# A new order for every engine and 76 dummy matmuls in place of 196 in a fused tokenizer, attention and expert kernel

## The edit

`ORDER` is replaced; nothing else is. Each engine has the same instructions as before in another order, apart from the dummies: 18 groups with 76 matmuls stand in place of 39 groups with 196. The banks that `plan` hands out follow from the new string. The 8 wide matmuls of zeros ahead of the first transfer (line 827) stay.

```diff
--- before.py
+++ after.py
@@ -102,29 +102,28 @@
          "w_out": ["w_x2"], "w_ft": ["w_fT"], "w_route": ["w_top"], "early": ["silu", "gate"], "hidden": ["silu", "gate"]}
 
 ORDER = """
-    keep.0.12 tap.0 a_stats.0 prep_qk.0 tap2.0 tok_copy.0 tap.1 keep.1.4 tok_turn.0 tap2.1 tok_place.0 keep.2.4 wvo.0 tok_turn.1 a_turn.0 prep_mask.0 a_rstd.0
-    keep.3.8 tok_copy.1 keep.4.12 a_qk.0 keep.5.8 bb.0 a_kr.0 a_norm.0 a_turn.1 wvo_copy.0 cen.0 tok_place.1 prep_id.0 keep.6.4 a_qk.1 keep.7.4 a_bias.0
-    prep_ln1.0 a_xT.0 a_turn.2 a_stats.1 a_rstd.1 keep.8.4 a_kv.0 a_square.0 keep.9.4 a_stats.2 a_qk.2 keep.10.4 a_norm.1 a_kv.1 keep.11.4 a_turnq.0 a_rstd.2
-    a_r.0 a_norm.2 scale.0 a_xT.1 keep.12.4 scale.1 a_fourth.0 a_n2.0 scale.2 bb_copy.0 a_r.1 keep.13.4 scale.3 a_r.2 a_n2.1 a_kr.1 keep.14.4 a_bias.1 scale.4
-    a_square.1 high.0 a_kv.2 keep.15.8 high.1 keep.16.4 kv_out.0 a_n2.2 a_turnq.1 a_xT.2 scale.5 a_fourth.1 a_rq.0 keep.17.4 b_mix.0 keep.18.4 a_turnq.2
-    kv_sum.0 b_mix.1 kv_end.0 a_q2.0 prep_ffn.0 keep.19.4 b_h1.0 b_turn.0 a_square.2 b_mix.2 high.2 b_hl.0 b_stats.0 a_fourth.2 a_kr.2 b_rq.0 a_rq.1 b_turn.1
-    a_rq.2 kv_rsqrt.0 a_end.0 keep.20.4 b_h1.1 high.3 b_hl.1 a_end.1 a_end.2 b_projk.0 b_stats.1 b_projq.0 b_h1.2 b_rr.0 keep.21.4 b_hqT.0 b_hl.2 b_turn.2
-    b_hT.0 b_rqc.0 keep.22.4 b_projk.1 b_hT.1 b_rr.1 b_rq.1 keep.23.4 b_hqT.1 keep.24.4 a_q2.1 a_bias.2 b_projk.2 b_projq.1 b_turnq.0 b_qs.0 a_q2.2 b_rr.2
-    keep.25.4 b_stats.2 b_hT.2 b_ropek.0 b_qs.1 b_turnk.0 b_rqc.1 b_ropek.1 b_va.0 keep.26.4 low.0 b_turnk.1 b_rq.2 b_putq.0 keep.27.4 low.1 b_va.1 max.0.0
-    b_putk.0 b_hqT.2 b_ropek.2 b_rqc.2 b_projq.2 row_max.0.0 max.1.0 b_putk.1 row_max.1.0 max.2.0 b_turnq.1 b_turnk.2 row_max.2.0 max.3.0 b_tab.0 max.4.0 b_va.2
-    b_qs.2 max.4.1 b_putq.1 row_turn.0 keep.28.4 b_turnq.2 b_putk.2 row_split.0 max.5.0 max.5.1 row_max.3.0 score.0.0 row_max.4.0 row_max.4.1 row_max.5.0
-    row_max.5.1 low.2 score.0.1 max.6.0 max.6.1 b_tab.1 score.0.2 weigh.0.0 b_ropeq.0 high.4 b_tab.2 row_put.0 row_split.1 weigh.0.1 b_putq.2 exp.0.0 row_turn.1
-    max.7.0 row_max.6.0 exp.0.1 keep.29.4 exp.0.2 row_max.6.1 own_rs.0 b_ropeq.1 row_max.7.0 max.7.1 keep.30.4 row_put.1 score.1.0 exp.1.0 score.1.1 max.8.0
-    row_max.7.1 score.1.2 max.8.1 b_ropeq.2 exp.1.1 row_max.8.0 score.1.3 score.1.4 exp.1.2 row_max.8.1 score.1.5 exp.1.3 max.8.2 weigh.0.2 row_max.8.2
-    weigh.1.0 weigh.1.1 scale.6 weigh.1.2 exp.1.4 weigh.1.3 weigh.1.4 low.3 exp.1.5 row_split.2 weigh.1.5 high.5 row_turn.2 w_out.0 keep.31.4 score.2.0
-    score.2.1 y_copy.0 row_put.2 high.6 keep.32.4 score.2.2 score.2.3 y_copy.1 score.2.4 exp.2.0 score.2.5 keep.33.4 exp.2.1 exp.2.2 score.2.6 low.4 own_d.0
-    keep.34.4 scale.7 score.2.7 w_out.1 exp.2.3 score.2.8 low.5 weigh.2.0 weigh.2.1 exp.2.4 exp.2.5 w_rs.0 weigh.2.2 w_x2.0 weigh.2.3 weigh.2.4 weigh.2.5
-    weigh.2.6 exp.2.6 w_x2.1 weigh.2.7 w_norm.0 weigh.2.8 exp.2.7 w_ft.0 w_out.2 keep.35.4 exp.2.8 w_norm.1 w_rs.1 w_route.0 y_copy.2 w_x2.2 w_fT.0 w_ft.1
-    high.7 keep.36.12 w_fT.1 w_rs.2 keep.37.4 w_route.1 keep.38.4 early.0 w_ft.2 w_top.0 w_fT.2 silu.0 early.1 w_norm.2 hidden.0 w_top.1 early.2 w_best.0
-    w_route.2 gate.0 r_init.0 hidden.1 silu.1 hidden.2 low.6 r_init.1 hidden.3 low.7 silu.2 gate.1 silu.3 hidden.4 w_top.2 gate.2 w_exp.0 hidden.5 gate.3 silu.4
-    hidden.6 hidden.7 gate.4 silu.5 combine.0 combine.1 w_exp.1 gate.5 combine.2 w_best.1 combine.3 silu.6 silu.7 combine.4 hidden.8 r_init.2 w_exp.2 w_best.2
-    gate.6 hidden.9 gate.7 silu.8 weight.0 silu.9 combine.5 combine.6 gate.8 weight.1 hidden.10 gate.9 combine.7 add.0 silu.10 combine.8 hidden.11 gate.10
-    combine.9 weight.2 keep.39.4 gate.11 weight.3 combine.10 add.1 combine.11 silu.11 add.2 weight2.0
+    prep_id.0 a_kr.0 tap.0 tap2.0 prep_mask.0 tap.1 tok_turn.0 a_kr.1 a_stats.0 tap2.1 prep_qk.0 wvo.0 tok_copy.0 tok_place.0 tok_turn.1 prep_ln1.0 a_turn.0
+    keep.0.8 a_rstd.0 a_norm.0 tok_copy.1 tok_place.1 wvo_copy.0 a_stats.1 a_stats.2 a_q2.0 a_norm.1 a_norm.2 a_qk.0 a_bias.0 keep.1.1 a_r.0 a_n2.0 cen.0 bb.0
+    a_kr.2 a_xT.0 a_rstd.1 scale.0 scale.1 a_r.1 a_bias.1 a_bias.2 a_rstd.2 a_turn.1 a_turn.2 keep.2.3 a_qk.1 a_kv.0 scale.2 scale.3 scale.4 a_square.0 keep.3.4
+    scale.5 keep.4.4 keep.5.4 bb_copy.0 a_fourth.0 a_r.2 a_xT.1 a_xT.2 a_qk.2 a_n2.1 a_square.1 a_kv.1 keep.6.5 high.0 keep.7.5 a_turnq.0 a_fourth.1 a_kv.2
+    keep.8.6 a_n2.2 a_rq.0 kv_sum.0 kv_out.0 a_turnq.1 keep.9.3 b_mix.0 b_mix.1 a_square.2 a_q2.1 a_q2.2 a_turnq.2 kv_end.0 a_fourth.2 b_tab.0 b_tab.1 high.1
+    prep_ffn.0 b_turn.0 keep.10.9 b_h1.0 b_hl.0 high.2 b_mix.2 b_turn.1 a_end.0 a_rq.1 b_h1.1 kv_rsqrt.0 a_rq.2 a_end.1 a_end.2 b_rq.0 b_stats.0 b_hl.1
+    b_stats.1 b_h1.2 b_hqT.0 b_rqc.0 b_projk.0 b_hqT.1 b_ropeq.0 b_tab.2 b_projq.0 b_projq.1 b_ropeq.1 b_rr.0 b_rq.1 b_hT.0 b_hT.1 b_rr.1 b_qs.0 b_turn.2
+    keep.11.7 b_projk.1 b_hl.2 b_rr.2 b_projk.2 b_hT.2 b_qs.1 keep.12.2 b_turnk.0 b_stats.2 b_turnq.0 b_projq.2 b_putk.0 b_putq.0 b_turnk.1 b_ropek.0 b_rqc.1
+    b_hqT.2 b_rq.2 max.0.0 b_putk.1 b_ropek.1 b_ropek.2 b_rqc.2 high.3 max.1.0 row_max.0.0 max.2.0 b_turnq.1 b_va.0 row_max.1.0 b_turnk.2 b_qs.2 row_max.2.0
+    b_va.1 b_ropeq.2 b_putq.1 keep.13.2 high.4 own_rs.0 max.3.0 max.4.0 max.4.1 row_split.0 b_putk.2 row_turn.0 own_d.0 b_va.2 max.5.0 b_turnq.2 low.0
+    row_max.3.0 low.1 low.2 row_put.0 max.5.1 r_init.0 low.3 b_putq.2 row_max.4.0 row_max.4.1 row_max.5.0 score.0.0 score.0.1 score.0.2 max.6.0 row_max.5.1
+    max.6.1 exp.0.0 exp.0.1 exp.0.2 row_split.1 weigh.0.0 weigh.0.1 weigh.0.2 low.4 low.5 row_turn.1 max.7.0 max.7.1 y_copy.0 row_put.1 max.8.0 score.1.0
+    score.1.1 score.1.2 row_max.6.0 row_max.6.1 score.1.3 max.8.1 row_max.7.0 row_max.7.1 max.8.2 exp.1.0 score.1.4 score.1.5 exp.1.1 exp.1.2 row_max.8.0
+    exp.1.3 exp.1.4 exp.1.5 row_max.8.1 row_max.8.2 weigh.1.0 weigh.1.1 weigh.1.2 low.6 weigh.1.3 weigh.1.4 weigh.1.5 row_turn.2 w_out.0 r_init.1 row_split.2
+    high.5 high.6 score.2.0 row_put.2 score.2.1 score.2.2 score.2.3 low.7 y_copy.1 scale.6 exp.2.0 score.2.4 score.2.5 score.2.6 score.2.7 w_x2.0 exp.2.1
+    scale.7 exp.2.2 score.2.8 w_out.1 weigh.2.0 weigh.2.1 weigh.2.2 weigh.2.3 weigh.2.4 weigh.2.5 weigh.2.6 weigh.2.7 weigh.2.8 w_x2.1 keep.14.1 w_norm.0
+    w_norm.1 w_out.2 exp.2.3 exp.2.4 exp.2.5 exp.2.6 exp.2.7 exp.2.8 keep.15.4 w_rs.0 w_x2.2 w_rs.1 y_copy.2 w_ft.0 w_ft.1 w_route.0 early.0 w_top.0 early.1
+    w_norm.2 keep.16.6 w_route.1 w_ft.2 high.7 w_fT.0 w_fT.1 w_rs.2 w_top.1 early.2 w_fT.2 r_init.2 w_best.0 hidden.0 hidden.1 hidden.2 hidden.3 silu.0 silu.1
+    keep.17.2 silu.2 gate.0 gate.1 silu.3 w_exp.0 w_exp.1 hidden.4 hidden.5 hidden.6 silu.4 silu.5 gate.2 gate.3 gate.4 gate.5 w_route.2 w_top.2 hidden.7
+    hidden.8 w_best.1 w_exp.2 w_best.2 hidden.9 silu.6 silu.7 silu.8 silu.9 combine.0 combine.1 combine.2 gate.6 combine.3 combine.4 weight.0 gate.7 gate.8
+    hidden.10 combine.5 combine.6 combine.7 combine.8 add.0 weight.1 gate.9 gate.10 weight.2 hidden.11 combine.9 combine.10 gate.11 weight.3 add.1 add.2 silu.10
+    silu.11 weight2.0 combine.11
 """
 
 
```

## The program it belongs to

```python
h = tok(x, W)                       # patches of 16 along T, rfft, real and imaginary parts @ W.T
h = concatenate([h, txt], axis=1)   # 9 tiles of 128 tokens, 64 channels
h = h + attn(layernorm(h))          # q, k centred, squared, normalised; (v + q2 @ (k2.T @ v) / sqrt(N)) @ W_out + b_out
h = h + ffn(layernorm(h))           # the lines below

def ffn(x):
    h = rmsnorm(x, ln1_w)
    q, k, v = rope(h @ wq.T), rope(h @ wk.T), h @ wv.T       # 4 heads, 2 key heads, 16 wide
    att = softmax(causal(q @ k.T / sqrt(16)))
    x = x + (att @ v) @ wo.T
    flat = rmsnorm(x, ln2_w)
    probs = softmax(flat @ router_w.T); top 2 of 8, renormalised
    for e in range(8):
        out += weights[:, e] * ((silu(flat @ w1[e].T) * (flat @ w3[e].T)) @ w2[e].T)
    return x + out
```

## The kernel as it stood

| | before |
|---|---|
| time, median of 3 runs | 93.82 us (87.52 to 108.04) |
| the profiled execution, span of its slowest core | 86.1 us |
| spans of the eight cores | 83.6 to 86.1 us |
| TensorE matmul busy | 78.6 us (91%), 773 instructions |
| VectorE busy | 53.8 us (63%) |
| ScalarE busy | 42.1 us (49%) |
| GpSimd busy | 35.0 us (41%) |
| dummy matmuls, line 850 | 196 |

### Profiler output for the unedited kernel

The page is one execution under the profiler, slowest core; times in us unless marked ns, Lnnn a source line. Parts: engine busy times, 40 slices in busy tenths (PEclk is TensorE's granted clock), DMA queues, the critical chain, the costliest instruction groups (busy, mean ns, idle before and its releaser), DMA issues.

```text
span 86.1 us, 2132 instructions; the slowest of 8 cores (83.6 to 86.1 us)
## 1 busy us (share of the span) xinstructions
PE 78.6 (91%) x773; PEld 64.0 (74%) x773; DVE 53.8 (63%) x247; ACT 42.1 (49%) x105; POOL 35.0 (41%) x68
## 2 busy tenths in 40 slices
PE   3967899998999999999998999999997999999950
PEld 1336655664979898989996767778766999999940
DVE  0002100039999693899999999933567599999550
ACT  3200000116587756756475596969962598233200
POOL 7960000000020939815857909045014875105820
PEclk9999999999999999999999999999999999999999
DMA  1799999998332000000100000000000000000001
GB/s 21 103 356 291 307 309 314 200 203 198 84 126 113 4 0 0 0 0 0 35 7 0 8 0 8 16 19 0 0 4 8 0 0 0 8 0 0 0 0 34
DMA packets 2074, 5.97 MB, mean 69 GB/s; under 512 B 1088, under 2 KB 1184, under 8 KB 1680
## 3 DMA queue, kind: packets, MB, share of 16 engines
q1 hardware_dynamic: 2064, 5.84, 25.6%
HBM read 5.61 MB, written 0.07 MB: 66 GB/s over the span
## 4 chain that ended last, share of the span: by engine, by line
PE 64%; DVE 13%; ACT 6%; DMA 5%; POOL 5%; issue 3%; POOLq 1%; SPq 1%; DVEq 0%
PE bank L850 14%; PE bank L882 8%; PE bank L1052 6%; DMA Wt<-in_w_tok 5%; PE bank L1035 4%; PE bank L1016 4%; POOL R L429 3%; PE bank L833 3%; PE bank L919 3%; PE bank L975 2%; PE bank L930 2%; PE bank L932 2%; PE bank L1082 2%; ACT SI L555 2%; DVE HH L790 2%
## 5 line engine op out<-in xcount | busy, mean ns | idle before, releaser
L850 PE MATMUL bank<-zeros 128*128 128x128 bf16 x196 | 17.3, 226 | 0.8 <-DVE G L565 0.8
L850 PEld LDWEIGHTS bank<-zeros 128*128 128x128 bf16 x196 | 12.5, 101 | 2.9 <-issue 1.4
L369 POOL TENSOR_TENSOR K2R<-QK,st 128x192 f32<-128x192 f32 x3 | 1.5, 506 | 19.8 <-DVE st L641 19.7
L882 PE MATMUL bank<-X,G 128*64 128x256 f32 x64 | 9.2, 453 | 0.0
L616 DVE BATCH_NORM_STATS2 BN<-H 128x6 f32<-128x64 f32 x18 | 2.8, 209 | 9.8 <-ACT H L461 9.8
L357 POOL TENSOR_TENSOR WL<-WR,WH 128x341 fp32r<-128x341 f32 x8 | 7.2, 908 | 3.8 <-ACT WH L453 3.8
L534 ACT ACTIVATE PR<-bank,bias 128x384 f32<-128x384 f32 (+2 forms) x18 | 8.0, 530 | 1.0 <-PE bank L1035 0.9
L555 ACT ACTIVATE SI<-bank,bias 114x288 f32<-114x288 f32 (+1 forms) x12 | 5.7, 502 | 5.5 <-PE bank L1082 5.4
L1082 PE MATMUL bank<-FT,WH 128*114 128x288 f32 (+5 forms) x30 | 8.1, 302 | 0.1
L882 PEld LDWEIGHTS bank<-X,G 128*64 128x64 f32 x64 | 5.2, 164 | 3.5 <-issue 2.1
L1125 PE MATMUL bank<-W,HH 114*96 114x64 f32 (+2 forms) x78 | 7.8, 252 | 0.0
(11 more groups left out here) (177 smaller groups left out, 184.8 us busy)
## 6 DMA issues: line engine op xcount, KB each, us to landing
X<-in_x SPq DMA_DIRECT2D x2, 1088.0 KB, 9.1
WR<-in_w_exp SPq DMA_DIRECT2D x2, 682.2 KB, 17.7
W<-in_w SPq DMA_DIRECT2D x1, 684.0 KB
cst<-in_consts SPq DMA_DIRECT2D x1, 452.0 KB, 11.8
small<-in_w_small SPq DMA_DIRECT2D x1, 403.0 KB, 14.4
Wt<-in_w_tok SPq DMA_DIRECT2D x1, 315.0 KB
HO<-H SPq DMA_DIRECT2D x3, 24.0 KB, 2.4
DO<-D SPq DMA_DIRECT2D x3, 24.0 KB, 1.8
```

The source lines that it names most:

```text
L850: pe.matmul(unread[:, 0:P], zeros[:, 0:P], zeros[:, 0:P], start=True, stop=True)
L882: ins = pe.matmul(dst[C * h:C * h + C, 0:half * NPATCH], G[:, i, :], X[:, b, q, half * h:half * h + half, j:j + NPATCH], start=(i == 0), s ...
```

## Expected

The prediction took TensorE's own queue, dummies included, to bound the kernel. From the 86.1 us span it took 3.4 us for dummies and 0.4 us at the tail, giving 82.3 us of span; it forecast 84.3 us, range 81.0 to 90.0 us.

## On the chip

Run time went up by 5.0%.

| | before | after |
|---|---|---|
| time, median of all runs | 93.82 us (87.52 to 108.04) | 92.23 us (91.81 to 105.13) |
| ratio of after to before | | 1.0497 (95% interval 1.0419 to 1.0575) |
| profiled execution, span of its slowest core | 86.1 us | 90.5 us |
| spans of the eight cores | 83.6 to 86.1 us | 88.7 to 90.5 us |
| mean granted TensorE clock of a core | 0.977 to 1.000 | 0.866 to 0.901 |

The change made the kernel 5% slower. The medians do not show it, because in some executions of either kernel one die runs at a lower clock than the other and takes longer; the ratio, and every time of a kernel in the rest of this text, leaves these executions out, so that some kernels have only one time (the lowest are 87.52 us before and 91.81 us after).

The account below looks back on a forecast made before the run.

Parts of the forecast that it names:

- The dummies are part of the list, and half of their 6.8 us is gain: TensorE's queue, mostly 22 to 60 us: removing 120 dummies at 57 ns frees 6.8 us, half returning as idle, 3.4 us gained.
- The clock could fall in a short dependent stage: 5 us doubled, 89 us: Short dependent stages: fewer dummies halve the clock, 5 us of matmul work doubles, time near 89 us; slower by over 2%: 0.12.
- Operations are unchanged, so only waits and dummies count: Whole span: the sum took off only 3.4 us for dummies and 0.4 us at the tail, with no term for longer instructions.
- The first weighting starts 0.45 us sooner, so does the end: Tail: first weighting goes ahead of VectorE's gate of chunk 7, so GpSimd's additions start some 0.45 us earlier; 0.4 us in sum.
- The first 20 us give nothing: Start of the kernel: transfers are unchanged, so no gain was claimed there.

## Looking back

### Why the prediction was wrong

The prediction was 84.3 us, 81.0 to 90.0 us, and faster with a chance of 0.72. Measured were 91.8 to 92.3 us and a ratio of 1.050 (1.042 to 1.058).

**Main cause.** With 120 of 196 dummies gone, TensorE's granted clock falls from 1.00 to 0.50 (2.4 to 1.2 GHz) in two stretches on every core: for 3 to 10 us between 43 and 57 us, and for 7 to 10 us from 65 to 68 us on. The second, in the experts, costs 3.2 us: with the same order of work the way from their first matmul to the first weighting took 14.6 us, 9.4 us of it at half clock, and 11.4 us when 58 dummies in two waits kept the clock up, and those 58 alone brought the ratio from 1.050 to 1.012. With dummies brought back to 196 in the new order, the clock stayed at 1.00 on all eight cores from 20 to 84 us and the kernel took 89.0 to 89.7 us, beside 89.1 us for the kernel before. The converse too: the old order with 75 dummies took 96.4 us beside 88.6 to 89.4 us. The new order has a smaller share of its own: at full clock the way from the experts' first matmul to the first weighting is 11.4 us in it and 10.4 us in the old one. The Trainium skill, TensorE: Matmul & The Clock Gate, section "What's actually happening", knows two levels, half rate and full rate, set by how busy TensorE has been; the windows of 0.50 and 1.00 agree.

**"The dummies are part of the list, and half of their 6.8 us is gain."** This is the sum's main term: 120 dummies at 57 ns, 3.4 us of them gained. Its sign was right only while the clock holds. Cores that kept it with 76 dummies, once three of GpSimd's pieces were moved, took 82.4 to 84.3 us, in the median 83.9 us, against 85.6 us for the kernel before on the same chip: 1.7 us less, not 3.4. But the term treated a dummy as time on a queue and nothing else. It was also what kept the clock, and this is the step that failed: on the profiled core TensorE was busy for 77.6 us after and 78.6 us before, so what was taken out as dummies came back as slower matmuls.

**"The clock could fall in a short dependent stage: 5 us doubled, 89 us."** This was named as the rival and given 0.12. It is what happened, and worse: 92 us is 3 us above the 89 us named and outside the range. The rival counted one stretch, on top of the 3.4 us gain; there were two, 3.4 and 10.3 us long on the slowest core, and the gain did not remain. The chance was a mistake too, for no row of the kernel before showed the clock with fewer dummies. The place was half right: it fell in the middle stages, and then in the experts, where TensorE is busy without a break. There the idle time lay ahead of the stretch that paid: on the slowest core TensorE was busy for only 0.59 of the 2 us from 64 to 66 us, and the half clock came behind it, from 66.7 to 77.0 us.

**"Operations are unchanged, so only waits and dummies count."** The prediction took durations from before and did not ask which instructions would now run side by side. GpSimd's pieces of WL (the low part of the experts' weights, 0.90 us each) came to lie beside VectorE's second row split (a cast and a subtraction) and its second output sum. On the slowest core the cast of 0.17 us took 1.57 us, the subtraction behind it 0.82 us, the sum of 0.22 us 1.60 us; on the other cores the cast took 0.63 to 1.01 us. With three of the pieces moved, the cast was back at 0.17 us. The Trainium skill, SBUF — State Buffer, section "Who interferes with whom", says that VectorE shares a pair of ports with GpSimd, that a cast in a fast mode or an instruction with two inputs in SBUF contends for it, and that the loser waits for the whole instruction. The trace agrees with who waits for whom; on the slowest core the cast was held past the end of one GpSimd instruction, to the end of the next. In the new order the second of these holds lies in front of the experts' half clock: on none of the 32 cores of four kernels where the waits were filled with dummies or the pieces were moved away was the clock below 1.00 between 66 and 77 us; with the holds unfilled it was on eight of eight in the kernel after, and on one of eight, in the one execution traced, with only the first hold removed. The holds are not needed for it, though: in the old order with 75 dummies, where the sums took 0.22 us, six of eight cores had half clock in the experts. Nor did the first hold start the half clock of the middle: on seven of eight cores that began at 43 to 46 us, and the held cast at 48.5 to 49.7 us. What starts it there, beyond the number of dummies, stays open.

**"The first weighting starts 0.45 us sooner, so does the end."** It did not show. The weighting waited for TensorE (30 matmuls, 2.86 us in all, stood right ahead of it on the chain), not for VectorE's gate. Even with the clock held by 58 more dummies it came 11.4 us behind the experts' first matmul, beside 10.4 us in the kernel before: 1.0 us later instead of 0.45 us sooner. From there to the end nothing changed: 6.2 us before, 6.3 us after.

**"The first 20 us give nothing."** Right. In the kernel after the clock is half somewhere between 8 and 16 us on seven cores, before on two, and the first transposes still start at 17.88 us, beside 17.91 us.

### What to carry to other kernels

A dummy matmul may not be priced by its 57 ns alone: before taking it away, ask of each stretch what else would keep TensorE at work, and look at the granted clock of all cores, since the slowest of eight sets the time and one fallen core (93.7 us, where the other seven took 84.0 to 85.6 us) is enough. When orders are laid anew, check which GpSimd and VectorE instructions come to lie side by side, above all in front of a step for which TensorE waits, and fill a wait that must stay. A kernel that keeps the clock in most runs or on most cores is not yet a faster one.

### What was not expected of the hardware

- TensorE lost its clock with hardly a gap in the trace: on the slowest core of the old order with 75 dummies it was busy 4.74 of 5.00 us between 30 and 35 us, and had half clock from 34 to 58 us, although it was busy in nearly all of it. (Ends of matmuls are modelled in the profile, so this share may be too high.)
- Which core falls changes from run to run of the same program: cores 0 and 7, core 0 alone, cores 2 and 4, core 3 alone in four runs of one kernel.
- A VectorE instruction held by GpSimd does not always get its turn when GpSimd's current instruction ends. On the slowest core of the kernel after, the cast that began 0.2 us into three back-to-back pieces of 0.87 us each (2.62 us for three) ended at 50.90 us, with the second piece (49.12 + 2 x 0.87 = 50.86 us), and the subtraction behind it ended with the third. Where the cast began inside the second piece, as on core 1 (48.76 us, with that piece ending at 47.66 + 2 x 0.88 = 49.42 us), it was held only to the end of that piece (49.46 us).
